# Routed experts padded to 128 places in place of 256, beside attention on one core

**Profiler page.** One profiled execution on the slowest core, in us unless ns is written; L12 is line 12 of the kernel. 1 busy time (PEld: TensorE's weight loads), 2 busy tenths in 40 slices (PEclk: granted clock), 3 DMA queues, 4 the chain that ended last, 5 costly groups with the idle time before them and its releaser, 6 DMA issues.

```text
span 649.8 us, 11246 instructions
## 1 busy us (share of the span) xinstructions
PE 548.9 (84%) x3500; PEld 275.7 (42%) x3500; DVE 506.1 (78%) x1084; ACT 431.7 (66%) x723; POOL 218.5 (34%) x270
## 2 busy tenths in 40 slices
PE   0737578878799999999999999999999999979696
PEld 0713243223255554555455544555545554433121
DVE  5686767666988889888888889888888888957691
ACT  2625500545778877788778887788777887766574
POOL 3417757710003331233312332133321333124370
PEclk9969955557999999999999999999999999979789
DMA  9807653212431544314434143432444414203721
GB/s 264 263 2 217 196 168 93 66 51 60 105 101 34 146 121 114 101 49 137 124 97 117 47 134 114 125 104 59 123 119 117 117 48 121 68 30 105 174 84 47
DMA packets 69801, 70.87 MB, mean 109 GB/s; under 512 B 15984, under 2 KB 49008, under 8 KB 69744
## 3 DMA queue, kind: packets, MB, share of 16 engines
q1 hardware_dynamic: 65136, 60.65, 33.5%
q0 software_dynamic: 4608, 9.51, 4.5%
HBM read 45.85 MB, written 23.74 MB: 107 GB/s over the span
## 4 chain that ended last, share of the span: by engine, by line
PE 59%; ACT 14%; DVE 12%; issue 6%; SPq 4%; DMA 4%; POOL 2%; DVEq 0%; ACTq 0%; POOLq 0%
PE ps L1047 17%; PE ps L985 16%; PE ps L1035 12%; DVE neg_max L830 6%; PE ps L1024 3%; PE ps L1057 3%; ACT h_f L674 3%; ACT L675 3%; ACT L674 3%; PE ps L1005 3%; DMA k_rows<-k_split 2%; SPq L498 2%; ACT probs L682 2%; PE ps L1013 1%; ACT x_cols L695 1%
## 5 line engine op out<-in xcount | busy, mean ns | idle before, releaser
L682 ACT ACTIVATE probs<-ps 128x512 f32<-128x512 f32 x512 | 278.0, 596 | 160.5 <-PE ps L991 160.5
L830 DVE TENSOR_REDUCE neg_max<-ps 128x1 f32<-128x512 f32 x512 | 329.5, 685 | 67.6 <-PE ps L985 55.1
L985 PE MATMUL ps<-k_rot,q_stack 32*128 32x512 f32 x512 | 138.7, 535 | 44.6 <-DVE neg_max L830 27.3
L1047 PE MATMUL ps<-probs,v_pair 128*32 128x512 f32 x1024 | 146.9, 648 | 0.1
L991 PE MATMUL ps<-q_stack,k_rot 32*128 32x512 f32 x512 | 135.0, 523 | 0.0
L985 PEld LDWEIGHTS ps<-k_rot,q_stack 32*128 32x128 f32 x512 | 52.7, 196 | 178.0 <-DVE neg_max L830 120.1
L1035 PE MATMUL ps<-scratch,h_f 128*128 128x128 f32 x640 | 93.7, 290 | 0.5
L587 POOL DMA_INDIRECT y_tokens<-y_rows,y_ids x80 | 78.1, 977 | 33.5 <-issue 18.3
L1035 PEld LDWEIGHTS ps<-scratch,h_f 128*128 128x128 f32 x640 | 78.3, 193 | 23.2 <-issue 15.3
L1024 PE MATMUL ps<-x_cols,scratch 128*128 128x256 f32 x320 | 78.8, 389 | 0.0
L854 DVE TENSOR_TENSOR h_f<-ps,bias 128x512 f32<-128x512 f32 x80 | 55.0, 688 | 29.4 <-PE ps L1024 29.4
(11 more groups left out here) (103 smaller groups left out, 415.6 us busy)
## 6 DMA issues: line engine op xcount, KB each, us to landing
scratch<-in_w_experts SPq DMA_DIRECT2D x80, 256.0 KB, 2.6
x_slots<-pads SPq DMA_DIRECT2D x20, 260.0 KB, 6.3
x_rows<-x_slots SPq DMA_DIRECT2D x20, 260.0 KB, 3.1
q_stack<-q_rows SPq DMA_DIRECT2D x128, 36.0 KB
q_rows<-q_split SPq DMA_DIRECT2D x16, 256.0 KB
b_rows<-in_b_experts SPq DMA_DIRECT2D x40, 64.0 KB, 3.3
xs<-in_x SPq DMA_DIRECT2D x8, 256.0 KB, 4.3
k_rows<-k_split SPq DMA_DIRECT2D x16, 128.0 KB
```

What stands on the lines that cost most here:

```text
L682: A.activation(probs[:, t % 8, :], ps[:, scalar_bank("exp", t), :], ACT.Exp, scale=SCALE)\
L830: V.tensor_reduce(neg_max[:, u % 2, 4 * j + c:4 * j + c + 1], ps[:, vector_bank("maxima", t), :], AX.X, ALU.max, negate=True).then_inc(vec ...
L985: T.matmul(ps[:, vector_bank("maxima", 2 * i + j - j0), :], q_stack[r, u % 4, P * c:P * (c + 1)], k_rot[r, u // 2 % 3, :], start=True, sto ...
L1047: ins = T.matmul(ps[32 * j:32 * j + 32, 7, :], v_pair[:, u // 2 % 2, c, VW * j:VW * j + 32], probs[:, 4 * (c % 2) + j, :], start=(c == 0), ...
```

**Timings so far.**

| | before |
|---|---|
| median of 3 runs (lowest to highest) | 650.31 us (646.27 to 653.55) |
| profiled execution, its span | 651.63 us, 649.8 us |
| busy PE / PEld | 548.9 us (84%) / 275.7 us (42%) |
| busy DVE / ACT / POOL | 506.1 / 431.7 / 218.5 us |
| chain that ended last, by engine | PE 59%, ACT 14%, DVE 12%, issue 6%, DMA 4% |
| HBM read / written | 45.85 / 23.74 MB |

**Computes.**

```python
xn = _layernorm(x)
s = _L0_attn_ref(xn, ...)        # 16 heads of 8, softmax attention mixed with a linear memory read
g = _silu(_L0_ffn_ref(xn, ...))  # top 2 of 8 experts, each 128 -> 512 (exact GELU) -> 128
x = x + s * g
...
# _L0_ffn_ref
topk_values, topk_indices = jax.lax.top_k(router_logits, TOP_K)
topk_weights = jax.nn.softmax(topk_values)
h1 = jax.nn.gelu(jnp.einsum('bth,efh->btef', x, w1) + b1, approximate=False)
expert_outputs = jnp.einsum('btef,ehf->bteh', h1, w2) + b2
mixed_output = jnp.sum(take_topk(expert_outputs) * topk_weights, axis=2)
```

**Patch.** Shares are rounded up to 128 places; a block of 512 has four quarters with up to four experts. The worst case then needs 18 blocks in place of 20, spread over the same slots. `hidden` issues four matmuls of 128 columns in place of two of 256; each quarter loads its own weights. The second weights (`w2`) now lie in the memory of `xs`, so x is loaded a second time at the end, before the last sum. The first bias is stored beside the first weights in DRAM and comes with them in one transfer. The filler matmuls ahead of slot 0 are gone, those after the last block stay.

```diff
-HS = BS // 2
-HALVES = (TOP * BATCH * SEQ + EXPERTS * (HS - 1)) // HS
-BLOCKS = (HALVES + 1) // 2
-FILLS = BATCH * SEQ // HS
+QS = BS // 4
+QUARTERS = (TOP * BATCH * SEQ + EXPERTS * (QS - 1)) // QS
+BLOCKS = (QUARTERS + 3) // 4
+FILLS = BATCH * SEQ // QS
...
-MOE_FIRST, MOE_STEP = 21, 10
+START = [21 + 10 * n + 2 * (10 * n // 18) for n in range(BLOCKS + 1)]
...
-        scratch = sb("scratch", [P, 4096])
-        w1 = scratch[:, 0:2048].rearrange("p (b h w) -> p b h w", b=2, h=2)
-        w2 = scratch[:, 2048:4096].rearrange("p (b h w) -> p b h w", b=2, h=2)
+        scratch = sb("scratch", [P, 8 * WB])
+        w1 = scratch[:].rearrange("p (b h w) -> p b h w", b=2, h=4)
+        w2 = xs[:].rearrange("p t d -> p (t d)").rearrange("p (b h w) -> p b h w", b=2, h=4)
...
-        bias = sb("bias", [P, 2, 2, FT])
-        b2_rows = sb("b2_rows", [P, 2, 2, DM])
+        bias = w1[:, :, :, FF:WB]
+        b2_rows = sb("b2_rows", [P, 2, 4, DM])
...
-                for h in range(2):
-                    e = expert(2 * n + h)
-                    sp.dma_start(w1[:, n % 2, h], w_experts[bass.ds(e, 1)].rearrange("a p w -> p (a w)")[:, 0:FF])\
-                      .then_inc(w1_in[n % 2], 16)
-                    sp.dma_start(bias[:, n % 2, h, :], b1_experts[bass.ds(e, 1)].rearrange("a p w -> p (a w)"))\
+                block_experts[n] = [expert(4 * n + h) for h in range(4)]
+                for h, e in enumerate(block_experts[n]):
+                    sp.dma_start(w1[:, n % 2, h], w1_experts[bass.ds(e, 1)].rearrange("a p w -> p (a w)"))\
                       .then_inc(w1_in[n % 2], 16)
...
+                        sp.dma_start(xs[:, b * TPB:(b + 1) * TPB, :], x_view[:, b]).then_inc(x_back[b], 16)
...
+                pool.wait_ge(x_back[b], 16)
                 pool.wait_ge(f_prod, b + 1)
                 pool.tensor_tensor(att[:, r, :], att[:, r, :], xs[:, r, :], ALU.add).then_inc(fin_ready, 1)
...
-            grid = [P, 2 * BLOCKS, EXPERTS]
+            grid = [P, 4 * BLOCKS, EXPERTS]
...
-                for h in range(2):
-                    r = slice(HS * h, HS * (h + 1))
+                for h in range(4):
+                    r = slice(QS * h, QS * (h + 1))
                     ins = T.matmul(ps[:, vector_bank("hidden", n, f), r], w1[:, n % 2, h, P * f:P * (f + 1)], x_cols[:, r],
                                    start=True, stop=True)
...
-                if k < 0:
-                    keep_busy(k, 256)
-                elif k > MOE_FIRST + MOE_STEP * BLOCKS + 5 and k % 2 == 1:
-                    keep_busy(k, 512)
+                if k > START[BLOCKS] + 5 and k % 2 == 1:
+                    keep_busy(k)
```

More of the change, by code:

```diff
@@ L60 @@
 MEMW = 65
+WB = FF + FT
 LN_EPS = 1e-5
@@ L77 @@
 C_IOTA, C_FILL, C_HALF = 3 * P, 3 * P + 8, 3 * P + 8 + FILLS
-C_NEXT = C_HALF + 2 * BLOCKS
+C_NEXT = C_HALF + 4 * BLOCKS
 C_KONE = C_NEXT + EXPERTS * TILES
@@ L122, in block_at @@
 def block_at(k, offset):
-    n = (k - MOE_FIRST - offset) // MOE_STEP
-    return n if (k - MOE_FIRST - offset) % MOE_STEP == 0 and 0 <= n < BLOCKS else None
+    return START.index(k - offset) if k - offset in START[:BLOCKS] else None
 def hidden_at(k):
@@ L132, in gelu_at, with load_slot @@
 def gelu_at(k):
-    return block_at(k, MOE_STEP + 1)
+    return START.index(k - 1) - 1 if k - 1 in START[1:] else None
 def result_at(k):
-    last = k - (MOE_FIRST + MOE_STEP * BLOCKS + 2)
-    if 0 <= last < 4:
-        return BLOCKS - 1, last
+    if 0 <= k - START[BLOCKS] - 2 < 4:
+        return BLOCKS - 1, k - START[BLOCKS] - 2
     for q in range(4):
-        n = block_at(k, MOE_STEP + 2 + 2 * q)
-        if n is not None and n < BLOCKS - 1:
-            return n, q
-    return None
+        n = block_at(k, 2 + 2 * q)
+        if n is not None and n >= 1:
+            return n - 1, q
+    return None
+def load_slot(t):
+    return t - (t - 6) % 8
 def first_part_at(k):
[L150 to L154, removed]
-def rows_part_at(k):
[L159 to L163, removed]
-def second_part_at(k):
[L168 to L172, removed]
+    return next((n for n in range(BLOCKS) if k == load_slot(START[n] - 5)), None)
+def rows_part_at(k):
+    return next((n for n in range(BLOCKS) if k == load_slot(START[n] - 3)), None)
+def second_part_at(k):
+    return next((n for n in range(BLOCKS) if k == load_slot(START[n] + 6)), None)
 def readers():
@@ L223, in scalar_bank, with build @@
     return 4 + SCALAR[item] % 3
-def build(nc, x, wq, wk, wv_router, mem_block, mem_weight, w_experts, b1_experts, b2_experts, consts_in, out):
+def build(nc, x, wq, wk, wv_router, mem_block, mem_weight, w1_experts, w2_experts, b2_experts, consts_in, out):
     ctx = ExitStack()
@@ L250, in build @@
         fills = consts[:, C_FILL:C_FILL + FILLS]
-        half_no = consts[:, C_HALF:C_HALF + 2 * BLOCKS]
+        quarter_no = consts[:, C_HALF:C_HALF + 4 * BLOCKS]
         carry = consts[:, C_NEXT:C_NEXT + EXPERTS * TILES]
@@ L312, in build @@
         over = probs[:, 3, 256:256 + EXPERTS * FILLS].rearrange("p (e j) -> p e j", e=EXPERTS)
-        passed = probs[:, 4, 0:2 * BLOCKS * EXPERTS].rearrange("p (n e) -> p n e", e=EXPERTS)
+        passed = probs[:, 4:6, :].rearrange("p a s -> p (a s)")[:, 0:4 * BLOCKS * EXPERTS].rearrange("p (n e) -> p n e", e=EXPERTS)
         top_f = sb("top_f", [P, TILES, 2])
@@ L322, in build @@
         slots = sb("slots", [P, 2, TILES], U32)
-        expert_f = sb("expert_f", [P, 2 * BLOCKS])
-        expert_of = sb("expert_of", [P, 2 * BLOCKS], I32)
+        expert_f = sb("expert_f", [P, 4 * BLOCKS])
+        expert_of = sb("expert_of", [P, 4 * BLOCKS], I32)
         ps = ctx.enter_context(nc.psum_tensor("ps", [P, 8, SEQ], F32))
@@ L368, in build @@
         y_in = [sem(f"y_in{b}") for b in range(BATCH)]
+        x_back = [sem(f"x_back{b}") for b in range(BATCH)]
         f_sum, f_tanh, f_silu, f_prod, fin_ready, stored = (
@@ L375, in build @@
         out_view = out.rearrange("b (q p) d -> p b q d", p=P)
-        x_slot_blocks = x_slots.rearrange("(n h p q) d -> n p h (q d)", h=2, p=P, q=2)
+        x_slot_blocks = x_slots.rearrange("(n q p) d -> n p q d", q=4, p=P)
         y_token_tiles = y_tokens[0:TOP * BATCH * SEQ].rearrange("(k b q p) d -> k b p q d", k=TOP, b=BATCH, q=TPB)
         W_LOADS = 6
-        PART_IN = 4 * 16
+        FIRST_IN, SECOND_IN = 4 * 16, 8 * 16
         def unit_columns(u):
@@ L400, in _ @@
             for n in range(BLOCKS):
-                sp.dma_start(x_slot_blocks[n], pads[:].rearrange("p (h q) d -> p h (q d)", h=2)).then_inc(zeros_stored, 16)
+                sp.dma_start(x_slot_blocks[n], pads[:]).then_inc(zeros_stored, 16)
             sp.wait_ge(setup, 1)
@@ L437, in expert @@
                 return sp.value_load(expert_of[0:1, k:k + 1], min_val=0, max_val=EXPERTS - 1)
+            block_experts = {}
             def first_part(n):
@@ L458, in rows_part @@
                     sp.wait_ge(y_gated, n - 3)
-                sp.dma_start(x_rows[:, n % 4].rearrange("p (h q) d -> p h (q d)", h=2), x_slot_blocks[n])\
+                sp.dma_start(x_rows[:, n % 4], x_slot_blocks[n])\
                   .then_inc(rows_in[n % 4], 16)
             def second_part(n):
+                if n == 0:
+                    sp.wait_ge(xn_ready, BATCH)
+                    sp.wait_ge(xn_pool, BATCH)
                 if n >= 2:
                     sp.wait_ge(small_free, SMALL["result", n - 2, 3] + 1)
-                for h in range(2):
-                    e = expert(2 * n + h)
-                    sp.dma_start(w2[:, n % 2, h], w_experts[bass.ds(e, 1)].rearrange("a p w -> p (a w)")[:, FF:])\
+                for h, e in enumerate(block_experts[n]):
+                    sp.dma_start(w2[:, n % 2, h], w2_experts[bass.ds(e, 1)].rearrange("a p w -> p (a w)"))\
                       .then_inc(w2_in[n % 2], 16)
@@ L768, in _ @@
             link(V.tensor_tensor(start_half, end_half, halves_of, ALU.subtract), wait=False)
-            grid = [P, 2 * BLOCKS, EXPERTS]
-            link(V.tensor_tensor(passed, end_half.unsqueeze(1).to_broadcast(grid), half_no.unsqueeze(2).to_broadcast(grid),
+            grid = [P, 4 * BLOCKS, EXPERTS]
+            link(V.tensor_tensor(passed, end_half.unsqueeze(1).to_broadcast(grid), quarter_no.unsqueeze(2).to_broadcast(grid),
                                  ALU.is_le))
-            link(V.scalar_tensor_tensor(out=base, in0=start_half, scalar=float(HS), in1=below_sum,
+            link(V.scalar_tensor_tensor(out=base, in0=start_half, scalar=float(QS), in1=below_sum,
                                         op0=ALU.mult, op1=ALU.add), wait=False)
@@ L853, in slot @@
                         dve.wait_ge(vector_full, VECTOR["hidden", n, f] + 1)
-                        V.tensor_tensor(h_f32[:, n % 2, f, :].rearrange("p (h s) -> p h s", h=2),
-                                        ps[:, vector_bank("hidden", n, f), :].rearrange("p (h s) -> p h s", h=2),
```

(42 more changed lines are left out.)

**Predicted.** The prediction took TensorE to set the pace around the change and summed 650.3 - 18.6 + 8 - 3 + 1 + 4 to about 641.7 us. It predicted 641 us, range 630 to 652.

**After the run.** Slower: a run takes 1.7% more time than it did.

| | before | after |
|---|---|---|
| median (lowest to highest, runs) | 648.29 us (643.57 to 653.55, 4) | 658.29 us (651.82 to 664.75, 4) |
| ratio, 95% interval | 1 | 1.0172 [1.0117, 1.0228] |
| profiled execution, its span | 651.63 us, 649.8 us | 664.75 us, 662.9 us |

The kernel got slower by 1.7%, outside the range of 630 to 652 us.

The account below looks back on a forecast made before the run.

Parts of the forecast that it names:

- the block's work is added to the path almost whole: Around the change: TensorE sets the pace, and one block's 9.3 us of its matmuls and transposes lengthen the path.
- The reload: At the end: the second load of x, 2.1 MB, needs 7 us at 296 GB/s; counted as plus 4 us.
- The saving: In the blocks: removing two of twenty takes away 18.6 us.
- the split of the hidden matmuls: In the 18 blocks: 128-column matmuls in place of 256-column ones add up to 11.7 us, counted as plus 8.
- The lead slots: Ahead of slot 0: without fillers the 13 lead slots run at VectorE's rate, minus 3 us.
- The rival: First block at 0.50 clock doubles its 9.3 us, hidden matmuls cost 11.7, reload 7: about 658 us; slower by over 1%: 0.15.
- the wider routing tensors: On VectorE: wider routing tensors add 1 us, an estimate.

Follow-up runs that it names:

- the control: The kernel before with its two small maxima-row transfers per unit issued by ScalarE in place of SyncE: 667.13 us, ratio 1.0314 to the kernel before.
- both edits: The changed kernel without the second load of x and with weights of two quarters loaded per block in place of four: 630.97 us, ratio 0.9851.

**Why the prediction was wrong.**

The main cause: the change makes TensorE wait for transfers that its added loads hold up, for the 8 KB rows of score maxima that open each unit of eight slots and, in the loop, for a block's own rows (260 KB). A block of four quarters loads eight pieces of weight where one of two halves loaded four (37.9 MB in all against 21.0), and x comes a second time. In the profile the loop lost 16.0 us to such waits and to the lower clock behind them, the reload of `y_tokens` at the end took 9.1 us more than before, and 1.7 us more went after it, not traced further. That is 26.8 us against a saving of 13.7. With half the weights and no second x, and all the rest of the change kept, the kernel took 630.97 us; with the change whole 658.29 us, and the kernel before 646.39 and 648.29 us beside them.

- **The step that failed: the sum had no term for the weights.** The prediction said that "the block's work is added to the path almost whole" and counted matmuls; the diff's second set of weight loads per block, 16.9 MB, stood in no term. It was worth 16.0 us in the profile. By times, loading the weights of two quarters per block in place of four took the ratio to the kernel before from 1.0172 to 0.9934, some 15 us. In that run no slot between 48 and 221, most of the loop, was longer than others with the same work, where the change whole lost 12.5 us. With as many loads of half the bytes 5.2 of the 12.5 were left in the profile, but the ratio fell only to 1.0091.
- **The reload was mis-sized.** I counted +4 us for 2.1 MB at 296 GB/s in a stretch where TensorE waits already. It took 9.1 us, and not by its bytes alone: the loads stand in SyncE's program ahead of the next unit's maxima rows, and 24 of them (16 before), 20.4 us of issuing, kept rows that were ready at 604.05 until 616.42; TensorE stood for 12.24 us in place of 5.12. With the maxima rows issued by ScalarE in both kernels, the change cost this stretch 1.5 us.
- **The saving came out right by luck, two errors that cancel.** I put two fewer blocks at -18.6 us, the sum of TensorE's matmul time of 9.3 us each, and the split of the hidden matmuls at +8, net -10.6. With half the weight loads taken away, the slots 48 to 221, which hold two blocks fewer, took 10.8 us less than before. But a block is worth 10.8 / 2 = 5.4 us: the 1.16 us of a result step lengthen a slot only from 1.32 to 1.53 us, since VectorE's two reductions alone fill 1.29 us of it. And the split costs at most 0.1 us a block: 32 matmuls of 128 columns took 4.00 us, 16 of 256 took 3.99. I had priced the 128-column matmul by groups of eight (1.16 us), a short burst; 24 in a row took 2.94 us, 0.12 us each.
- **The lead slots were right.** -3 us foreseen for the 13 slots ahead of slot 0 without their fillers. From the lead's first reduction to slot 0 it took 24.1 us in the two profiled kernels with these fillers and 20.7 us in all six without, 3.4 us less.
- **The rival did not come.** The strongest way to slower had the 0.50 clock last through the first block, whose hidden matmuls began at 155.5 us. From 150 to 160 us the granted clock was 0.98, against 0.83 before. Its 11.7 us for hidden matmuls were wrong too; its 7 us for the reload were nearer than my 4. That the time met its 658 us is a coincidence.
- **Not separable:** the wider routing tensors, +1 us by estimate. The first reduction of the lead began at 87.6 us before and 88.1 after, but the same code began it at 87.9 to 91.4 us in the other runs.

The part of the weights is shown by the time of the run that takes half of them away. That of the second x is shown by its wait in the traces and, with half the weights gone, by medians of 639.43 us with it and 630.97 us without; with the second x alone taken away the loop's waits were 8 us larger in the profiled execution, and that kernel took 654.36 us (ratio 1.0187 [1.0001, 1.0373]), so its gain in time stayed inside the scatter. How the loop's part divides between SyncE's issuing, packets and bytes, and between waits and clock, stays open.

**What to carry to other kernels.**

When work is cut into smaller pieces to save padding, count what each piece must load as well as what it computes, and look in the issuing engine's program for the small urgent transfer behind the new ones: 16.9 MB in the shadow of full engines cost 16 us in the profile, in part by delaying 16 KB at a time. Price a removed step by the length of slots with and without it, not by its busy time. And spread large loads so that they do not stand ahead of a transfer the pacing engine needs next.

**What the runs showed of the hardware.**

- A queue of its own helped against order at the reload, not against the loop's waits. With the 8 KB rows issued by ScalarE the reload's wait went (slots 224 to 248: 51.0 us against 61.2), and the waits in the loop did not (384.8 us against 371.6 in the control). The Trainium skill, page "DMA: Bandwidth & Descriptors", section "Issuing engines are not separate DMA queues", states that transfers of all issuing engines run on the same 16 DMA engines, and that issuing from several saves only the time to initiate, "which is usually small relative to the DMA itself". The loop is in line with the first part; at the reload initiating was not small: many of the 24 loads took 0.8 us of SyncE each, some 20 us in all.
- Time to issue is not fixed: the same eight transfers of q rows took SyncE between 2.64 and 4.06 us in the kernel after. It did not follow the DMA share alone: 4.01 us from 281.86 us on, at a share of 0.75, and 2.81 us from 143.7 us on, at 0.98.
- The clock's rise after the lead differs between executions in which TensorE has the same work. Busy time by stretch of the kernel with both edits, and behind it of the kernel without the second x:

```profile
120.00:130.00 10.00, 7.59 (x52) 2.07 (x51) 7.79 (x15) 6.52 (x14) 7.56 (x9) 0.83 0.24 75
```

```profile
120.00:130.00 10.00, 8.13 (x40) 1.92 (x36) 5.54 (x10) 5.03 (x10) 7.57 (x8) 0.50 0.26 76
```

In the one the granted clock already rises from 0.50 (1.2 GHz) to 1.00 (2.4 GHz), in the other it is 0.50 throughout this stretch and rose near 135 us; in the kernel after, which does the same as that one up to the reload, it rose near 150 us. Slots 8 to 32 took 45.2 us with both edits, 48.1 us without the second x and 54.4 us in the kernel after. That is nearly as large as the whole effect studied here, and why the loop was read from slot 32 on and times by medians. Whether the early fillers bear on this is open: with them TensorE was 4.00 of 4 us busy from 92 to 96 us and the clock stayed at 0.50.
